# Selective scan in a Mamba layer: the product of u and B for two of four channel tiles moved to TensorE

**Profile.** One profiled execution on the slowest core, in us unless ns is written; L12 is line 12 of the kernel. 1 busy time (PEld: TensorE's weight loads), 2 busy tenths in 40 slices (PEclk: granted clock), 3 DMA queues, 4 the chain that ended last, 5 costly groups with the idle time before them and its releaser, 6 DMA issues. The chain is left out here.

```text
span 735.2 us, 16358 instructions; the slowest of 8 cores (729.8 to 735.2 us)
## 1 busy us (share of the span) xinstructions
PE 567.8 (77%) x5815; PEld 337.6 (46%) x5824; DVE 541.5 (74%) x1113; ACT 437.4 (59%) x1199; POOL 280.9 (38%) x296
## 2 busy tenths in 40 slices
PE   5978889999976968897755778886875497436796
PEld 2545578998872322332211334331633322225585
DVE  2976678888872689899989888999774558656522
ACT  1387777777753665665673445666244796453773
POOL 0400011111111069787876678899253100000332
PEclk9977899999998999999996999999985598759799
DMA  8320000000001000000000000000069800000000
GB/s 210 116 80 10 4 3 4 4 4 4 4 4 62 0 0 0 1 1 0 0 1 1 0 0 1 1 0 1 0 174 332 274 11 2 0 2 0 1 1 16
DMA packets 13067, 24.49 MB, mean 33 GB/s; under 512 B 3248, under 2 KB 7984, under 8 KB 12976
## 3 DMA queue, kind: packets, MB, share of 16 engines
q1 hardware_dynamic: 12976, 23.34, 10.6%
HBM read 23.07 MB, written 0.26 MB: 32 GB/s over the span
## 5 line engine op out<-in xcount | busy, mean ns | idle before, releaser
L1154 POOL TENSOR_TENSOR hc<-hh,cb 128x512 f32<-128x512 f32 x126 | 164.5, 1328 | 43.2 <-DVE hh L1300 36.0
L946 PE MATMUL ps_y<-hc,ident 128*128 128x512 f32 x256 | 141.6, 649 | 14.6 <-POOL hc L1154 8.6
L1059 ACT ACTIVATE ps_a<-dt,a_neg 128x512 f32<-128x512 f32 x128 | 88.5, 691 | 56.6 <-DVE hh L1300 54.7
L1300 DVE TENSOR_TENSOR_SCAN hh<-ps_a,bx 128x512 f32<-128x512 f32 x64 | 75.9, 1210 | 9.2 <-ACT ps_a L1059 8.8
L474 POOL TENSOR_TENSOR hf<-og,tc 128x62 f32<-128x62 f32 (+2 forms) x66 | 21.2, 321 | 159.8 <-ACT tc L458 114.7
L946 PEld LDWEIGHTS ps_y<-hc,ident 128*128 128x128 f32 x256 | 46.9, 200 | 67.9 <-POOL hc L1154 49.5
L1300 DVE TENSOR_TENSOR_SCAN hh<-ps_a,state,bx 128x512 f32<-128x512 f32 x64 | 77.6, 1263 | 0.2 <-DVE bx L1267 0.2
L1267 DVE TENSOR_TENSOR bx<-uu,ps_r 128x1536 f32<-128x1536 f32 x31 | 53.7, 1732 | 5.7 <-PE ps_r L855 5.7
L1135 POOL TENSOR_TENSOR bx<-uu,b 128x512 f32<-128x512 f32 x31 | 39.4, 1271 | 29.7 <-ACT b L1051 27.5
L376 PE MATMUL ps_o<-h,wq 128*128 128x32 f16 (+3 forms) x1216 | 48.5, 178 | 0.0
L1051 ACT ACTIVATE b<-ps_r 128x512 f32<-128x512 f32 x31 | 18.5, 597 | 45.9 <-DVE bx L1267 45.9
(11 more groups left out here) (449 smaller groups left out, 1390.9 us busy)
## 6 DMA issues: line engine op xcount, KB each, us to landing
g_h<-in_h1T SPq DMA_DIRECT2D x1, 4096.0 KB, 26.8
g_h<-in_h2T SPq DMA_DIRECT2D x1, 4096.0 KB, 34.2
w_f<-in_w_f SPq DMA_DIRECT2D x2, 1024.0 KB, 12.5
w_ada<-in_w_ada SPq DMA_DIRECT2D x1, 1536.0 KB, 7.6
xT<-in_xT SPq DMA_DIRECT2D x2, 512.0 KB, 8.3
wx<-in_Wx SPq DMA_DIRECT2D x2, 512.0 KB, 9.6
wh<-in_Wh SPq DMA_DIRECT2D x1, 1024.0 KB, 10.9
w_in<-in_w_in SPq DMA_DIRECT2D x1, 1024.0 KB, 7.3
```

What stands on the lines that cost most here:

```text
L946: nc.tensor.matmul(ps_y[:, c, :], ident[:, :], hc[:, c, :], start=False, stop=n == DS - 1, skip_group_check=True).then_inc(S["y"], 1)
L1059: nc.scalar.activation(ps_a[:, i % 2, :], dt[:, j, c, :], ACT.Exp, scale=a_neg[:, c, n:n + 1]).then_inc(S["ab"], 1)
L1154: nc.gpsimd.tensor_tensor(hc[:, c, :], hh[:, r % 2, c, :], cb[:, r % 3, :], ALU.mult).then_inc(S["hc"], 1)
L1300: nc.vector.tensor_tensor_scan(hh[:, r % 2, c, :], ps_a[:, i % 2, :], bx[:, r % 2, c, :], state[:, n, c:c + 1] if j else 0.0, ALU.mult, AL ...
```

**Starting point.**

| | before |
|---|---|
| median of three runs | 751.29 us |
| profiled execution | 736.86 us, span 735.2 us |
| busy: TensorE, VectorE | 567.8 (77%), 541.5 (74%) |
| busy: ScalarE, GpSimd | 437.4 (59%), 280.9 (38%) |
| granted TensorE clock, mean of core 0 | 0.891 |
| scans | x128, first starts at 259.6 us, last at 514.5 us |
| VectorE busy in 261 to 515 us | 234.3 of 254.0 us |

**Computes.**

```python
dt = softplus(dt_raw * w_dt + b_dt)
A_bar = exp(dt[..., None] * A)
Bx = dt[..., None] * Bp[:, :, None, :] * xc[..., None]     # u = dt * xc, times B of the step
def step(h, inp):
    a, bx, c = inp
    h = a * h + bx
    return h, sum(h * c[:, None, :], axis=-1)
```

**Modification.** For rows with n > 0, tiles 2 and 3 of the product are made by TensorE. For each piece of 128 time steps, u is turned once a chunk (time on partitions, `ut`), and B of the chunk is turned too (`bt`, time on partitions, one column a state). For each row ScalarE scales the identity by the state's column of `bt` into four diagonal squares (`dg`), two of them after the second decay and two after the third. TensorE multiplies the turned u by the square into ps_a, four matmuls of 128 columns a tile. The decay of these two tiles goes to SBUF (`aa`), and the scan reads it there and the product in ps_a. VectorE's product covers two tiles in those rows; GpSimd's and ScalarE's copy of B are made in rows 0 and 16 only. ps_f, ps_a and unused parts of z2, uu and bx hold the new data.

```diff
+    COLUMNS, COLUMNS_IN = 52, 58
+    ON_TURNED = (2, 3)
...
+        def turned(r):
+            return r % DS > 0
...
+                def columns_of_b(j):                                        # TensorE
+                    pe.wait_ge(S["v"], v_done(j + 1))
+                    for i in range(TL):
+                        last = nc.tensor.matmul(ps_f[:, i * DS:(i + 1) * DS], parts[:, j, i * P:(i + 1) * P], sel[:, 0:DS, 0],
+                                                start=True, stop=True, skip_group_check=True)
+                    last.then_inc(S["t_bt"], 1)
+                def turn_u(j, r):
+                    for at_c, c in enumerate(ON_TURNED):
+                        pe.wait_ge(S["scan"], r * CI + c + 1)
...
+                        for i in range(TL):
+                            last = nc.tensor.transpose(ps_a[:, c % 2, i * P:(i + 1) * P], uu[:, j, c, i * P:(i + 1) * P], ident[:, :])
+                        last.then_inc(S["t_ut"], 1)
+                def turned_b(r):
+                    pe.wait_ge(S["dg"], TL * turned_rows(r))
+                    for at_c, c in enumerate(ON_TURNED):
+                        pe.wait_ge(S["ut"], r // DS * len(ON_TURNED) + at_c + 1)
+                        pe.wait_ge(S["scan"], r * CI + c - 1)
+                        for i in range(TL):
+                            last = nc.tensor.matmul(ps_a[:, c % 2, i * P:(i + 1) * P], ut[r // DS][:, at_c, i, :], dg[:, r % 2, i, :],
+                                                    start=True, stop=True, skip_group_check=True)
+                        last.then_inc(S["bxp"], 1)
...
                     if n == 0 and j:
                         c_row(r + 1)
+                    if turned(r):
+                        turned_b(r)
                     for c in range(CI):
...
+                        if c == 1 and r in (0, DS - 1):
+                            turn_u(r // (DS - 1), r)
...
+                def spread_b(r, i):                                         # ScalarE
+                    act.wait_ge(S["bt"], r // DS + 1)
+                    if turned_rows(r - 2):
+                        act.wait_ge(S["bxp"], len(ON_TURNED) * turned_rows(r - 2))
+                    nc.scalar.activation(dg[:, r % 2, i, :], ident[:, :], ACT.Copy,
+                                         scale=bt[r // DS][:, i, r % DS:r % DS + 1]).then_inc(S["dg"], 1)
...
+                    to_sbuf = turned(r) and c in ON_TURNED
+                    if to_sbuf:
+                        act.wait_ge(S["scan"], i - CI + 1)
+                    elif i >= 2:
                         act.wait_ge(S["scan"], i - 1)
...
+                        if c in (1, 2) and r + 1 < ROWS and turned(r + 1):
+                            for i in (2 * c - 2, 2 * c - 1):
+                                spread_b(r + 1, i)
...
-                        if c == CI - 1 and r + 1 < ROWS and r % DS < DS - 1:  # GpSimd
-                            u_times_b(r + 1)
...
-                    nc.vector.tensor_tensor(bx[:, r % 2, 0:CI - 1, :], uu[:, j, 0:CI - 1, :],
-                                            ps_r[:, :].unsqueeze(1).broadcast_to([P, CI - 1, L]), ALU.mult).then_inc(S["bx"], 1)
+                    n = CI - len(ON_TURNED) if turned(r) else CI - 1
+                    nc.vector.tensor_tensor(bx[:, r % 2, 0:n, :], uu[:, j, 0:n, :],
+                                            ps_r[:, :].unsqueeze(1).broadcast_to([P, n, L]), ALU.mult).then_inc(S["bx"], 1)
...
+                        on_turned = turned(r) and c in ON_TURNED
+                        if on_turned:
+                            dve.wait_ge(S["bxp"], len(ON_TURNED) * (turned_rows(r) - 1) + ON_TURNED.index(c) + 1)
...
+                        by, plus = (aa[:, ON_TURNED.index(c), :], ps_a[:, i % 2, :]) if on_turned else (ps_a[:, i % 2, :], bx[:, r % 2, c, :])
+                        nc.vector.tensor_tensor_scan(hh[:, r % 2, c, :], by, plus,
                                                      state[:, n, c:c + 1] if j else 0.0, ALU.mult, ALU.add).then_inc(S["scan"], 1)
```

More of the change, by code:

```diff
@@ L736, in mamba @@
         names = "z_act u_pool b_in bx3 pad tap sq ms ln rstd xn xproj xp conv cv cth xc bc split dtp v abs exp soft dt u zp z_in zth z2 " \
-                "b_row c_row c_in ab bx scan kept hc hc_v y yz out x1"
+                "b_row c_row c_in ab bx scan kept hc hc_v y yz out x1 t_bt bt t_ut ut dg bxp"
         S = {n: s.sem("m_" + n) for n in names.split()}
@@ L740, in mamba @@
         hs = [hist[:, :, j * L:(j + 1) * L] for j in range(NCH)]
+        spare = (z2[:, 1, :, :], uu[:, 0, :, :])
+        ut = [t[:, 0:len(ON_TURNED), :].rearrange("p e (i c) -> p e i c", i=TL) for t in spare]
+        bt = [t[:, len(ON_TURNED), 0:TL * DS].rearrange("p (i n) -> p i n", i=TL) for t in spare]
+        aa = bx[:, 0, CI - 2:CI, :]
+        dg = bx[:, 1, CI - 2:CI, :].rearrange("p u (i t) -> p u i t", i=TL)
         def fbank(j, c):
@@ L772, in bx_done, with turned_rows @@
             return CI + r
+        def turned(r):
+            return r % DS > 0
+        def turned_rows(r):
+            return sum(turned(q) for q in range(r + 1))
         def on_pe(j, c):
@@ L796, in front @@
                         if j:
-                            pe.wait_ge(S["v"], v_done(j))
+                            pe.wait_ge(S["bt"], j)
                         for k in range(KD):
@@ L861, in c_row @@
                         pe.wait_ge(S["bx"], bx_done(r))
-                        pe.wait_ge(S["b_in"], r)
+                        if not turned(r):
+                            pe.wait_ge(S["b_in"], r // DS)
                     else:
@@ L866, in c_row @@
                                      stop=True).then_inc(S["c_row"], 1)
+                def columns_of_b(j):
[7 more added lines that the diff above has]
+                        pe.wait_ge(S["scan"], r * CI + c + 1)
+                        if j:
+                            pe.wait_ge(S["u"], CI - len(BY_POOL) + c + 1)
+                        else:
+                            pe.wait_ge(S["u_pool"], at_c + 1)
+                        for i in range(TL):
[10 more added lines that the diff above has]
+                        last.then_inc(S["bxp"], 1)
                 def skip(j, c):
@@ L882, in project @@
                             pe.wait_ge(S["z2"], CI * (j + 1))
-                            pe.wait_ge(S["v"], v_done(min(j + 2, NCH)))
+                            pe.wait_ge(S["bt"], NCH)
                         if j * TL + i:
@@ L928, in _ @@
                 z(0, ZP[3])
+                columns_of_b(0)
                 front(1, MS)
@@ L947, in _ @@
                                          skip_group_check=True).then_inc(S["y"], 1)
+                        if c == 1 and r in (0, DS - 1):
+                            turn_u(r // (DS - 1), r)
                         if c == 1 and r + 1 < ROWS and not (n == 0 and j):
                             c_row(r + 1)
+                        if r * CI + c == COLUMNS:
+                            columns_of_b(1)
                         if j + 1 < NCH:
@@ L1044, in z, with columns_of_b, take_turned @@
                         nc.scalar.activation(th[:, c % 2, :], z_source(j, c), ACT.Tanh, scale=0.5).then_inc(S["zth"], 1)
+                def columns_of_b(j):
+                    act.wait_ge(S["t_bt"], j + 1)
+                    if j:
+                        act.wait_ge(S["bx"], bx_done(1))
+                    nc.scalar.activation(bt[j].rearrange("p i n -> p (i n)"), ps_f[:, 0:TL * DS], ACT.Copy).then_inc(S["bt"], 1)
+                def take_turned(j, at_c):
+                    act.wait_ge(S["t_ut"], j * len(ON_TURNED) + at_c + 1)
+                    if j:
+                        act.wait_ge(S["bx"], bx_done(DS - 1))
+                    nc.scalar.activation(ut[j][:, at_c, :, :].rearrange("p i c -> p (i c)"), ps_a[:, ON_TURNED[at_c] % 2, :],
+                                         ACT.Copy).then_inc(S["ut"], 1)
+                def spread_b(r, i):
[4 more added lines that the diff above has]
+                                         scale=bt[r // DS][:, i, r % DS:r % DS + 1]).then_inc(S["dg"], 1)
                 def b_row(r):
-                    if r >= 3:
-                        act.wait_ge(S["bx3"], r - 2)
                     act.wait_ge(S["b_row"], r + 1)
@@ L1056, in decay @@
                     act.wait_ge(S["dt"], j * CI + c + 1)
-                    if i >= 2:
+                    to_sbuf = turned(r) and c in ON_TURNED
+                    if to_sbuf:
+                        act.wait_ge(S["scan"], i - CI + 1)
+                    elif i >= 2:
                         act.wait_ge(S["scan"], i - 1)
-                    nc.scalar.activation(ps_a[:, i % 2, :], dt[:, j, c, :], ACT.Exp,
+                    if r in (1, DS) and not to_sbuf and c < 2:
+                        act.wait_ge(S["ut"], r // DS * len(ON_TURNED) + c + 1)
```

(28 more changed lines are left out.)

**Effect.** The edit cost 2.0% of the run time.

| | before | after |
|---|---|---|
| median | 748.57 us (5 runs, 740.22 to 764.13) | 760.76 us (5 runs, 756.22 to 781.11) |
| ratio after to before | | 1.0201, 95% interval 1.0144 to 1.0257 |
| profiled execution, core 2: span | 732.4 us | 749.1 us |
| scans on core 2, start of first and of last | 258.1 and 513.0 us | 257.7 and 529.5 us |
| VectorE busy in the stage, core 2 | 237.1 of 257 us | 218.2 of 273 us |

The kernel became 2.0% slower. In the profiled execution of the changed kernel four cores ran at a lower granted clock (0.833 to 0.870) and took up to 779.2 us, so core 2 is read here (749.1 us, clock 0.908), beside core 2 of the kernel before (732.4 us).

A forecast was written before the change was run, and what follows sets the result against it. VectorE was taken to set the pace, its third scan now waiting for TensorE's product. Plain rows +8, the other 13 rows -6, turning u and ScalarE's copies +5 gave +7 us on 740 to 751: 756 us, between 740 and 772.

The forecast's parts named there:

- TensorE's product comes 3.6 us after the fourth scan: Second-chunk plain row: TensorE's product, in program order behind B row and ps_y, is there at 453.2, fourth scan ending 449.6.
- Plain rows lose some 0.5 us: Second-chunk plain rows: VectorE waits about 1.1 us at the third scan against 0.55 saved, a loss of some 0.5 us.
- The saving of 0.55 a row: VectorE's product shrinks from three tiles (1.73 us) to two (about 1.18), saving 0.55 us a row, 16 over 30 rows.
- 17 rows in which VectorE has nothing else ahead of the third scan: Scan stage: about 17 of the 30 rows are plain, and their loss adds 8 us.
- in the other 13 rows work of VectorE hides most of the wait: In 13 of 30 rows VectorE's own work ahead of the third scan hides most of the wait: -6 us.
- the 7 us forecast: Whole kernel: sum of plain rows +8, other rows -6 and turning u with ScalarE's copies +5, on 740 to 751 us.
- 5 us for turning u and for ScalarE's copies: Turning u at two places and ScalarE's four more copies a row, which delay decays, add some 5 us.
- the chain through the B row: TensorE's product follows ps_y, behind the B row, which waits for ScalarE's C row copy, after the decay awaiting the fourth scan.
- The strongest way to the other side, 739 us, by an earlier copy of the C row: ScalarE copies the C row earlier than shown, the wait shrinks under 0.3 us, some 12 us are saved: 739 us.

**Why the prediction was right in its direction and short in its size.**

**Main cause.** The kernel became 2.0% slower (ratio 1.0201) because TensorE reached its new product late by program order. The group of matmuls that the third scan of a row needs (the first scan that reads TensorE's product) stood behind two others: the B row, which waits for ScalarE's copy of the C row, and the fourth ps_y matmul of the row before, which waits for GpSimd's last product and then takes 0.86 us itself. VectorE's third scans waited 43.8 us, against 16.0 us saved on its product, and ahead of 28 of the 29 scans that waited it was TensorE's product that ended last (41.5 us). With only that group moved ahead of the B row and of ps_y, all matmuls kept, these waits for TensorE were 9.1 us and the ratio was 1.0001; with it moved ahead of ps_y alone, 17.2 us and 1.0045. In the Trainium skill, "Perfetto Trace Analysis", section "Sequencer Loop", an engine reads its instructions in turn and each waits for its semaphores; by that a matmul whose inputs are ready is held by the one ahead of it. The trace agrees: in a plain row the scan that released the group ended 1.2 us after the fourth scan (518.68), and the group began only at 520.02, 2.5 us after the fourth scan.

**"TensorE's product comes 3.6 us after the fourth scan" was right where TensorE has nothing else.** The trace after shows 3.67 in such a row (517.50 to 521.17). The group took 1.05 us, as worked out from a shorter one. Where TensorE also had a matmul of the output projection ahead of the group, the third scan began 4.53 us after the fourth (446.68 to 451.20), though VectorE had only two scans to do in between.

**"Plain rows lose some 0.5 us" was mis-sized: they lost 0.87** (6.37 to 7.24 us, product to product). The row of the kernel before was taken as four scans of 1.26 and a product of 1.73, 6.8 us, by adding durations. Neighbouring VectorE instructions overlap: two scans show as one stretch of 2.43 us, about 1.2 a scan, and the plain row took 6.37. So VectorE arrived at the third scan after 2.35 us and not 2.5, and waited 1.3 and not 1.1; a scan that has waited loses the overlap on top. The saving of 0.55 a row was right (the product fell by 0.53 us, 16.0 us in all). The forecast counted 17 rows in which VectorE has nothing else ahead of the third scan; the trace has 14. They waited 1.75 us each, and became 11.4 us longer in all (third scan to third scan) where +8 was forecast.

**The step that failed: "in the other 13 rows work of VectorE hides most of the wait".** There are 16 such rows, and their third scans still waited 1.2 us on average, 19.3 us in all. They became 4.7 us longer where 6 us less was forecast, and these 10.7 us are as much as the whole difference between the 7 us forecast and the 16.9 by which the stage grew (what the turning of u and the squares cost is inside the measured figures). TensorE often has work of the front or of the output projection in the same rows, and its group waits behind that too. Two of them show it: row 8 went from 7.98 to 9.91 us, row 25 from 7.35 to 9.15. Row 8 after the change, core 2:

```profile
334.16 1.24 DVE L1279 SCALAR_TENSOR_TENSOR xc<-th,cv 128x512 f32<-128x512 f32 x1
...
334.71 1.88 PE L843 MATMUL ps_f<-xc,w_bc 128*128 128x512 f32 x4
...
336.43 1.84 PE L912 MATMUL ps_a<-bx,z 128*128 128x128 f32 x15
...
337.58 1.22 DVE L1394 TENSOR_TENSOR_SCAN hh<-bx,ps_a 128x512 f32<-128x512 f32 x1 [2.18 <-issue]
```

VectorE did 1.24 us of its own work and still waited 2.18 us, since TensorE had four records of another matmul from 334.71 and reached the group at 336.43.

**The "5 us for turning u and for ScalarE's copies"** cannot be told apart from the rest in the traces. The row behind the first turning of u alone grew by 5.1 us (7.80 to 12.91), of which the late group is a part.

**Which link of the chain holds was named only by half.** The prediction told the chain through the B row, which waits for the copy of the C row. With the B row alone moved behind the group the stage won back 5.6 of its 16.9 us and plain rows 0.16 us each: GpSimd's last product ends 1.3 us after the fourth scan (518.84), as the copy does (518.81), and ps_y waits for it and then takes TensorE itself. A chain read from the times of one trace names what came last there; with two waits that end within 0.2 us of each other, taking one away leaves the other.

**"The strongest way to the other side, 739 us, by an earlier copy of the C row" did not happen.** And even with the group in the best place of the three tried, the kernel took 739.22 us against 738.63 before: no gain, with VectorE's 16 us still saved.

**That 756 us lies near the 760.76 measured is in part luck.** The forecast put 7 us on some 749. In the two later comparisons the kernel before took 738.63 and 740.72 us, so the base was 8 to 10 us too high and the added term some 10 us too low.

**Where those 16 us went.** With the group ahead and only one of four product matmuls made (three quarters of its new product left out), the kernel took 721.75 us, ratio 0.9751, and VectorE's idle time in the stage fell from 37.0 to 20.5 us, near the 19.8 of the kernel before. So TensorE's added work takes what VectorE's shorter product gives: weight loads busy in the stage rose from 76.0 to 134.7 us. It shows in rows where TensorE has other work as well, not in plain ones (6.13 and 6.11 us). It isn't a lower clock: the granted clock in the two halves of the stage was 0.92 and 0.94 before and 0.94 and 0.97 after. What a quarter of the matmuls would do in the changed kernel's own order wasn't run, so how far load and order overlap there is open.

**ScalarE is not the cause.** The list of waits names its decay for 14.8 us ahead of the third scans, but the decay had ended 1 us or more before TensorE's product in all of them but one (2.2 us). Giving ScalarE's squares a later place made the changed kernel some 3 us slower in the stage, and changed nothing with the group ahead (ratios 1.0014 and 1.0001). Only with the group ahead does the decay come near: it was last for 6.1 us of the waits, TensorE still for 9.1.

**What to carry to other kernels.**

When work moves off the busiest engine to another one, the new home's program order decides: look up what stands ahead of the moved work there, and what each of those instructions waits for, row by row, also in the rows with extra work. Where an instruction waits for two engines, compare the ends of both before one is blamed. Put the moved work right where its own inputs are ready, ahead of instructions that wait for slower engines. Then count its time on the new engine in the busiest rows and not on average; here the mended order only brought the kernel back to where it was.

**What the runs showed of the hardware.**

- Four float32 products of 128 x 128 by 128 columns took 1.05 us: eight weight loads of 0.19 us each, spread over 0.98 us, start about 0.11 us apart, and so do their eight matmul records. The Trainium skill, "TensorE: Matmul & The Clock Gate", section "LDWEIGHTS (loading the stationary operand)", has a load at columns / 1.2 ns, by estimate 107 for 128 columns; the spacing in the trace agrees, the 0.19 us of one record are longer. What paces the group is not shown: a float32 ps_y matmul over 512 columns took 0.86 us in two records 0.43 apart, and a quarter of 0.43 is 0.11 as well.
- Scaling a 128 x 128 identity on ScalarE took 0.39 us, and 0.68 for two in a row, though it is a quarter of the elements of a decay (0.69). Four of them are 1.36 us a row, more than the copy of B (0.60) that they replace.
- A VectorE instruction that follows another without a wait starts before the first is shown as ended: 1.26 us of a scan count for 1.2, 1.73 of the product for 1.65 (493.33 to 494.98 before the change).
